# Graph attention on one core: gathered running sums against tiles of 128 sorted edges

## The chip, the cores and the metric

The kernel runs on one core of a Trainium2 chip. The metric is the time of one execution in microseconds of device time. The engines are called by the short names of the profile: PE is TensorE (PEld its weight loads), DVE is VectorE, ACT is ScalarE, POOL is GpSimd and SP is SyncE, which here only issues transfers.

## What is computed

The reference is a small graph network on 3125 nodes with 256 features and 50000 edges, sorted by their target node. Three layers of max pooling over edges and two mixtures of experts stand around the part that changes, the attention over edges with 8 heads of 32 features:

```python
h = (x @ W.T).reshape(n, H, D)
h_src, h_dst = h[src], h[dst]
alpha = jnp.einsum('ehd,hd->eh', h_src, a_src) + jnp.einsum('ehd,hd->eh', h_dst, a_dst)
enc = jax.nn.relu(edge_attr @ edge_W.T + edge_b).reshape(-1, H, D)
alpha = alpha + jnp.sum(enc * h_dst, axis=-1)
alpha = jnp.where(alpha >= 0, alpha, 0.2 * alpha)
amax = jax.ops.segment_max(alpha, dst, num_segments=n)
ex = jnp.exp(alpha - amax[dst])
denom = jax.ops.segment_sum(ex, dst, num_segments=n)
attn = ex / jnp.maximum(denom[dst], 1e-10)
out = jax.ops.segment_sum(h_src * attn[..., None], dst, num_segments=n)
```

## The kernel before, in words

The program is a row of stages: a prologue that loads and sorts out the edges, three calls of pool_layer, two mixtures (mixture, experts), and between the mixtures dense (the stage "heads", which writes head_table, 272 numbers per node: 256 features and two scores for each of 8 heads) and attention. Each stage clears its semaphores on POOL when it ends.

The 50000 edges lie in partition-major order: partition p holds 392 consecutive edges. pool_layer walks the 392 columns. POOL gathers the source rows of one column with one indirect transfer (L1059) into a ring of 7 or 8 groups of 7 columns, DVE takes the running maximum (L1095), SP stores each group to DRAM (L1218), and POOL waits for the store of the group whose slots it reuses. Beside it PE multiplies the 25 blocks of nodes by the first half of the weights and then idles until the columns are done. At the end the rows of each node's last edge are gathered back.

attention walks the same columns in rounds of two groups of 4. POOL gathers for each column the target rows and the source rows (L1445, 2 x 392 transfers). ACT copies the indices, the edge attributes and the source rows (L1387 to L1406) and takes the exponentials (L1410, L1411). PE encodes the edges (L1484). DVE multiplies encoding and target row (L1530), reduces by head (L1546), runs the maximum over columns (L1570), weighs the source rows (L1538), and carries a running weighted sum from column to column, fading it when the maximum grows (L1555, L1559). SP stores the states (L1664). All engines loop over 49 rounds with hardware loops. In the tail the ends of the 128 partitions are joined by turns on PE and scans on DVE (L1606 to L1637), the joined rows are scattered back (L1456), the state at each node's last edge is gathered (L1463, 25 transfers), divided by its sum and added to x.

## Time and profile before

| what | value |
|---|---|
| median of 3 runs | 4000.12 us (3999.91 to 4002.92) |
| the profiled execution | 4000.42 us |
| its span, first to last instruction | 3998.6 us |
| mean granted TensorE clock over the span | 0.622 |
| HBM traffic | 154 GB/s over the span |

### The profile page before, as it was taken

To read this page: it belongs to the slowest core of one execution; us is meant where nothing else is said; L and a number is where in the kernel's file an instruction comes from. 1 tells how busy PE (TensorE), PEld (TensorE's weight loads), DVE (VectorE), ACT (ScalarE), POOL (GpSimd) and SP (SyncE) were. 2 spreads that over 40 slices of the span, in tenths; PEclk is the share of its full clock that TensorE was granted. 3 is DMA by queue.
4 is the path that set the end of the run, shared out by engine and by line. 5 is a ranking of instruction groups with operands and counts; after the bars stand their busy time and mean duration, and the time that the engine had idled before them with its cause. 6 is when DMAs were issued, how large, how long until landed. Compare 5 with 4: busy or idle time off the path is not lost. (4 is left out here: it accounts for less than half of the span.)

```text
span 3998.6 us, 37717 instructions
## 1 busy us (share of the span) xinstructions
PE 1695.8 (42%) x8184; PEld 1223.5 (31%) x8184; DVE 1825.4 (46%) x4948; ACT 681.9 (17%) x2106; POOL 2330.7 (58%) x2404
## 2 busy tenths in 40 slices
PE   3540008300037200033899954333333333139995
PEld 2320005100023100023899941111111111039995
DVE  4334434333354333366000045777777777651223
ACT  2114411000002000011333321111111111011110
POOL 3777766777757777751222207777777777503331
PEclk8555556555565555565999975555555555559997
DMA  4666654666644666631313334555555555315434
GB/s 121 204 204 207 208 194 162 209 206 204 203 146 160 204 203 209 207 113 44 116 58 100 99 99 138 163 158 163 163 157 163 159 161 163 95 47 175 144 109 123
DMA packets 204759, 615.93 MB, mean 154 GB/s; under 512 B 53446, under 2 KB 75860, under 8 KB 204290
## 3 DMA queue, kind: packets, MB, share of 16 engines
q0 software_dynamic: 111552, 309.31, 27.4%
q1 hardware_dynamic: 79316, 286.86, 18.9%
q10 hardware_dynamic: 13806, 18.84, 1.9%
q8 instruction: 28, 0.46, 0.0%
q14 instruction: 57, 0.47, 0.0%
HBM read 366.76 MB, written 248.06 MB: 154 GB/s over the span
## 5 line engine op out<-in xcount | busy, mean ns | idle before, releaser
L1059 POOL DMA_INDIRECT sb_layer_state<-dram_table,sb_src_at x1176 | 1144.0, 973 | 438.3 <-issue 437.4
L1095 DVE SCALAR_TENSOR_TENSOR sb_layer_state<-sb_layer_state,sb_keep_neg 128x256 f32<-128x256 f32 x1173 | 570.0, 486 | 935.3 <-DMA sb_layer_state<-dram_table,sb_src_at 858.5
L1445 POOL DMA_INDIRECT sb_att_at_dst<-dram_head_table,sb_att_dst_slot x392 | 386.2, 985 | 203.7 <-issue 118.8
L1445 POOL DMA_INDIRECT sb_att_at_src<-dram_head_table,sb_att_src_slot x392 | 392.8, 1002 | 119.4 <-issue 104.8
L1984 PEld LDWEIGHTS ps_L_ffn_h<-sb_new,sb_L_ffn_w_in 128*128 128x128 f32 x3840 | 451.4, 193 | 9.6 <-issue 1.9
L1984 PE MATMUL ps_L_ffn_h<-sb_new,sb_L_ffn_w_in 128*128 128x128 f32 x3840 | 452.6, 277 | 2.4 <-ACT sb_new L2028 2.4
L2134 POOL DMA_INDIRECT dram_L_ffn_rows_out<-sb_new,sb_L_ffn_place x120 | 118.0, 983 | 493.7 <-DVE sb_new L2081 282.3
L1484 PE MATMUL ps_att_e<-sb_encode,sb_att_group_t 48*128 48x512 f32 x392 | 352.4, 1075 | 22.2 <-ACT sb_att_group_t L1398 20.9
L1182 PE MATMUL ps_layer_y<-sb_ident,sb_layer_state 128*128 128x128 f32 x6 | 2.1, 448 | 840.2 <-DVE sb_layer_state L1095 840.2
L1996 PE MATMUL ps_L_ffn_o<-sb_L_ffn_w_out,sb_new 128*128 128x256 f32 x1408 | 323.4, 379 | 0.0
L1478 PE MATMUL ps_att_g<-sb_ident,sb_att_edge_group 128*48 128x128 f32 x49 | 18.7, 381 | 618.9 <-PEq L1476 618.9
L1996 PEld LDWEIGHTS ps_L_ffn_o<-sb_L_ffn_w_out,sb_new 128*128 128x128 f32 x1408 | 258.3, 190 | 30.3
L1182 PEld LDWEIGHTS ps_layer_y<-sb_ident,sb_layer_state 128*128 128x128 f32 x6 | 0.9, 203 | 841.7 <-DVE sb_layer_state L1095 841.7
L1478 PEld LDWEIGHTS ps_att_g<-sb_ident,sb_att_edge_group 128*48 128x48 f32 x49 | 5.7, 116 | 693.5 <-PEq L1476 693.5
L2081 DVE TENSOR_TENSOR sb_new<-ps_L_ffn_o,sb_L_ffn_b 128x256 f32<-128x256 f32 x56 | 23.8, 424 | 395.9 <-PE ps_L_ffn_o L1996 395.9
L2129 POOL DMA_INDIRECT sb_new<-dram_L_ffn_x_table,sb_L_ffn_node x120 | 115.4, 962 | 138.5 <-issue 117.4
L1049 ACT COPY sb_layer_x_t<-ps_layer_x 128x256 f32<-128x256 f32 x75 | 27.9, 372 | 982.6 <-PE ps_layer_x L1195 982.6
L1484 PEld LDWEIGHTS ps_att_e<-sb_encode,sb_att_group_t 48*128 48x128 f32 x392 | 121.6, 325 | 190.3 <-issue 187.4
L2071 DVE TENSOR_TENSOR sb_new<-sb_cur,ps_L_ffn_h 128x512 f32<-128x512 f32 x64 | 44.0, 687 | 281.9 <-ACT sb_cur L2039 281.9
L1555 DVE TENSOR_TENSOR sb_att_faded<-sb_att_state,sb_att_decay 128x264 f32<-128x264 f32 x392 | 170.0, 434 | 0.1
L1559 DVE TENSOR_TENSOR sb_att_state<-sb_att_faded,sb_att_part 128x264 f32<-128x264 f32 x392 | 167.0, 426 | 0.1
L1175 PE MATMUL ps_layer_y<-sb_L_gnn_Wm,sb_layer_x_t 128*128 128x256 f32 x300 | 155.7, 674 | 10.4 <-ACT sb_layer_x_t L1036 2.2
(326 smaller groups left out, 2883.4 us busy)
## 6 DMA issues: line engine op xcount, KB each, us to landing
dram_states<-sb_layer_state SPq DMA_DIRECT2D x165, 896.0 KB, 4.4
dram_head_states<-sb_att_state SPq DMA_DIRECT2D x98, 544.0 KB
sb_L_ffn_w_in<-in_L_ffn_w_dram SPq DMA_DIRECT2D x38, 512.0 KB
sb_layer_state<-dram_table,sb_src_at POOLq DMA_INDIRECT x1176, 3.0
sb_L_ffn_w_in<-in_L_ffn_W_dram SPq DMA_DIRECT2D x11, 1024.0 KB
sb_L_ffn_w_out<-in_L_ffn_W_dram SPq DMA_DIRECT2D x11, 1024.0 KB
sb_L_ffn_w_out<-in_L_ffn_w_dram SPq DMA_DIRECT2D x19, 512.0 KB
dram_table<-sb_cur SPq DMA_DIRECT2D x10, 640.0 KB, 2.9
```

The source lines that it names most:

```text
L1059: pool.indirect_dma_start(out=state[:, c % U, :], out_offset=None, in_=table, in_offset=bass.IndirectOffsetOnAxis(ap=g.src_at[:, c:c + 1], ...
L1095: dve.scalar_tensor_tensor(out=state[:, c % U, :], in0=state[:, (c - 1) % U, :], scalar=g.keep_neg[:, c:c + 1], in1=state[:, c % U, :], op ...
L1175: pe.matmul(ps_y[:, b % 2, 0:D], x_t[:, b % 2, j * P:(j + 1) * P], weights[:, j, :], start=(j == 0), stop=False)
L1445: pool.indirect_dma_start(out=rows[:, k, :], out_offset=None, in_=table, in_offset=bass.IndirectOffsetOnAxis(ap=slot[:, k:k + 1], axis=0))\
L1484: last = pe.matmul(ps_e[:, k:k + 2, :].rearrange("p a f -> p (a f)"), group_t[:], g.encode[:, k:k + 2, :].rearrange("p a f -> p (a f)"), s ...
L1555: och.mark(dve.tensor_tensor(faded[:], by_head(state[:, (k - 1) % U, 0:A]), decay[:, oh, j, :].unsqueeze(2) .broadcast_to([P, H, HD + 1]), ...
L1559: och.mark(dve.tensor_tensor(by_head(state[:, k, 0:A]), faded[:], part[:, oh, H * j:H * (j + 1), :], ALU.add))
L1984: last = pe.matmul(ps_h[:, s, (j * HC + c) * P:(j * HC + c + 1) * P], w_in[:, k, j, half, c * P:(c + 1) * P], row_t[:, s, half * P:(half + ...
L1996: last = pe.matmul(ps_o[:, s, 0:D], act_t[:, s, c * P:(c + 1) * P], w_out[:, k, c, :], start=(c == 0), stop=(c == HC - 1))
L2071: dve.tensor_tensor(act_t[:, s, :], gate_t[:, s, :], ps_h[:, s, HC * P:2 * HC * P], ALU.mult)\
L2129: pool.indirect_dma_start(out=row[:, t % 2, :], out_offset=None, in_=m.x_table, in_offset=bass.IndirectOffsetOnAxis(ap=m.node[:, t:t + 1], ...
L2134: pool.indirect_dma_start(out=m.rows_out, in_=out[:, (t - 3) % 2, :], in_offset=None, out_offset=bass.IndirectOffsetOnAxis(ap=m.place[:, t ...
```

## The change

The attention no longer walks columns of partition-major edges. The sorted edges are cut into windows of 128, and a window is taken once for each block of 128 nodes that it touches: 416 tiles of 128 edges within one block, 8 to a batch, 52 batches. The target rows of a tile are then rows of one block, which lies in SBUF (rows, loaded once by SP), and a matmul with a 0/1 matrix (spread) brings them to the edges. Sums over the edges of one node within a tile are a second matmul with a 0/1 matrix (hot). Only source rows are gathered. The maximum over a node's edges is two scans (upward and downward) over a turned score matrix. The states are joined over tiles in the tail, and for each node the row of its last tile is gathered.

The tables that this needs are made in earlier stages: in pool_layer 2 (windows) ACT writes the edges by window to DRAM, with some twelve transfers and waits between them, and POOL gathers 104 x 4 windows at the end of the layer; in pool_layer 3 (tables) DVE works out local node numbers, flags and three bf16 parts of the edge attributes, ACT stores them, and PE turns indices. These pieces are hooked into the loop of DVE at groups 3 and 10 of layer 2 and at groups 2, 4 to 6 and 9 of layer 3. The ring of groups is 7 in all layers. The head weights are laid out so that each head has its 32 features and one score side by side. The edge encoding is a matmul in bf16 over 30 rows (three parts of attribute and weight).

The 0/1 matrix spread is built on ACT in two passes over 128 x 1024: the distance |node - partition|, then Relu(1 - distance).

```diff
+            @block.gpsimd
+            def _(pool):
+                for t in range(TILES):
+                    if t >= SLOTS and t % 4 == 0:
+                        pool.wait_ge(weighed, (t - SLOTS) // 4 + 1)
+                    pool.indirect_dma_start(
+                        out=at_src[:, t % SLOTS, :], out_offset=None, in_=table,
+                        in_offset=bass.IndirectOffsetOnAxis(ap=g.tile_src[:, t:t + 1], axis=0))\
+                        .then_inc(at_quad(t // 4)[0].sem, 16)
...
+                def front(p, blocks):
+
+                    i, j = p // PAIRS, p % PAIRS
...
+                    if p >= 1:
+                        pe.wait_ge(enc_taken, p)
+                    for t in range(2):
+                        at = P * (2 * j + t)
+                        end = pe.matmul(ps_e[:, t * D:(t + 1) * D], stack[:, i % 2, at:at + P], g.encode[:], start=True, stop=True)
+                    end.then_inc(encoded, 1)
+                    if p >= 2:
+                        pe.wait_ge(prod_done, p - 1)
...
+                        end = pe.matmul(ps_h[:, 2 * (p % 2) + t, 0:A], spread[:, i % 2, at:at + P],
+                                        rows[:, ds(blocks[2 * j + t], 1), :].rearrange("p a f -> p (a f)"), start=True, stop=True)
+                    end.then_inc(expanded, 1)
...
+                def sums(k):
+
+                    pe.wait_ge(weighed, k + 1)
+                    pe.wait_ge(hot_built, k + 1)
+                    for t in range(4 * k, 4 * k + 4):
+                        if t >= 2:
+                            pe.wait_ge(evicted, t - 1)
+                        pe.matmul(ps_sum[:, t % 2, 0:W], hot[:, k % 2, t % 4, :], part[:, k % 4, t % 4, :],
+                                  start=True, stop=True).then_inc(summed, 1)
...
+                for s in range(BATCHES + 3):
+                    if s < BATCHES:
+                        _, blocks = nc.values_load_multi_w_load_instructions(
+                            g.tile_block[0:1, B * s:B * (s + 1)], engines=[mybir.EngineType.PE], min_val=0, max_val=NB - 1)
+                        front(PAIRS * s, blocks)
+                    if s >= 3:
+                        sums(QUADS * (s - 3) + 1)
+                    if 1 <= s <= BATCHES:
+                        turn_scores(s - 1)
+                    if s < BATCHES:
+                        front(PAIRS * s + 1, blocks)
+                        front(PAIRS * s + 2, blocks)
+                    if 1 <= s <= BATCHES:
+                        turn_back(s - 1)
+                    if 2 <= s <= BATCHES + 1:
+                        sums(QUADS * (s - 2))
+                    if s < BATCHES:
+                        front(PAIRS * s + 3, blocks)
...
+                def build_spread(i):
+
+                    act.wait_ge(nodes_in[i % 2], 16 * (i // 2 + 1))
+                    if i >= 2:
+                        act.wait_ge(expanded, PAIRS * (i - 1))
+                    act.activation(spread[:, i % 2, :], nodes[:, i % 2, :], ACT.Abs, bias=other[:, 0:1], scale=1.0)\
+                       .then_inc(distance_built, 1)
+                    act.wait_ge(distance_built, i + 1)
+                    act.activation(spread[:, i % 2, :], spread[:, i % 2, :], ACT.Relu, bias=g.ones[:, 0:1], scale=-1.0)\
+                       .then_inc(spread_built, 1)
...
+                    if s < BATCHES:
+                        positive(PAIRS * s)
+                    if s >= 3:
+                        evict(QUADS * (s - 3) + 1)
+                    if s < BATCHES:
+                        positive(PAIRS * s + 1)
+                    if s + 1 < BATCHES:
+                        build_spread(s + 1)
+                    if s < BATCHES:
+                        positive(PAIRS * s + 2)
+                    if 1 <= s <= BATCHES:
+                        raise_scores(s - 1)
+                        send_parts(s - 1)
+                    if 2 <= s <= BATCHES + 1:
+                        evict(QUADS * (s - 2))
+                    if s < BATCHES:
+                        positive(PAIRS * s + 3)
...
+                for s in range(BATCHES + 2):
+                    new, last, old = s < BATCHES, 1 <= s <= BATCHES, s >= 2
+                    if last:
+                        finish_scores(s - 1)
                     if new:
...
+                        product(PAIRS * s)
+                    if last:
+                        scan_up(s - 1)
+                    if new:
+                        product(PAIRS * s + 1)
+                    if last:
+                        scan_down(s - 1)
+                    if last:
+                        argue(s - 1)
+                    if new:
+                        reduce_quad(QUADS * s)
+                    if last:
+                        cut_tops(s - 1)
                     if old:
...
+                        weigh(QUADS * (s - 2))
+                        build_hot(QUADS * (s - 2))
                     if new:
...
+                        product(PAIRS * s + 2)
+                        product(PAIRS * s + 3)
+                    if old:
+                        weigh(QUADS * (s - 2) + 1)
+                        build_hot(QUADS * (s - 2) + 1)
                     if new:
...
+                        reduce_quad(QUADS * s + 1)
```

In these pieces positive is the Relu of the encoding (two tiles, 128 x 512), product the multiplication of encoding and target row (two tiles, 128 x 528), reduce_quad its sum by head (four tiles), weigh the multiplication of the source rows of four tiles by their exponentials (128 x 1024), build_hot the comparison that makes hot (128 x 512), evict the copy of four sums from PSUM (128 x 272 each), raise_scores the Exp and send_parts two small copies. SP loads for each batch the node numbers (spread to 128 partitions), three pieces of the edge attributes and the flags, and stores the states of the batch four steps earlier.

## Rows read from the trace of the kernel before

**Rows 1.** The page's busy times, shares of the span and instructions.

```profile
PE 1695.8 (42%) x8184; PEld 1223.5 (31%) x8184; DVE 1825.4 (46%) x4948; ACT 681.9 (17%) x2106; POOL 2330.7 (58%) x2404
```

**Rows 2.** Windows (length, busy PE, PEld, DVE, ACT, POOL, clock, DMA): layer 2, loop, tail.

```profile
640.00:1163.00 523.00, 97.88 (x206) 49.60 (x204) 192.19 (x397) 16.91 (x52) 387.66 (x399) 0.50 0.60 198
...
2407.00:3440.00 1033.00, 371.08 (x441) 127.22 (x441) 748.36 (x2254) 183.00 (x585) 778.96 (x784) 0.50 0.52 158
3440.00:3502.00 62.00, 3.19 (x12) 1.80 (x12) 30.71 (x44) 1.00 (x5) 35.03 (x27) 0.50 0.25 70
```

**Rows 3.** Groups of the loop: line, operation, count, busy, mean ns, idle before.

```profile
L1445 POOL DMA_INDIRECT sb_att_at_src<-dram_head_table,sb_att_src_slot x392 | 392.8, 1002 | 119.4 <-issue 104.8 <-POOLq L1441 14.6
...
L1406 ACT COPY sb_att_kept<-sb_att_at_src 128x1024 f32<-128x1024 f32 x97 | 101.4, 1046 | 183.1 <-DMA sb_att_at_src<-dram_head_table,sb_att_src_slot 178.1
```

**Rows 4.** Waits of the loop: total us, times, longest.

```profile
DVE sb_att_score L1529 <- DMA sb_att_at_src<-dram_head_table,sb_att_src_slot: 282.7, 97, 13.3
```

**Rows 5.** Timeline of DVE in the loop: start, duration.

```profile
2815.42 1.22 DVE L1530 SCALAR_TENSOR_TENSOR sb_att_prod<-ps_att_e,sb_att_at_dst 128x1024 f32<-128x1024 f32 x1
2816.55 1.22 DVE L1538 TENSOR_TENSOR sb_att_part<-sb_att_kept,sb_att_part 128x1024 f32<-128x1024 f32 x1
...
2817.77 1.21 DVE L1546 TENSOR_REDUCE sb_att_prod_sum<-sb_att_prod 128x32 f32<-128x1024 f32 x1
```

**Rows 6.** Timeline of the attention's tail.

```profile
3439.94 0.43 DVE L1559 TENSOR_TENSOR sb_att_state<-sb_att_faded,sb_att_part 128x264 f32<-128x264 f32 x1
...
3440.90 0.41 DVE L1606 TENSOR_TENSOR_SCAN sb_att_top_runs<-sb_cont_neg,ps_att_g 8x128 f32<-8x128 f32 x1 [0.53 <-PE ps_att_g L1491]
...
3449.57 7.50 POOL L1456 DMA_INDIRECT dram_head_states<-sb_att_end_row,sb_first_end  x1 [4.57 <-DVEq L1638]
```

**Rows 7.** Durations of single lines: ns minimum/median/maximum, starts, form.

```profile
L1049 ACT COPY sb_layer_x_t<-ps_layer_x x75: 372/372/374, 601.5 to 1779.4; 128x256 f32<-128x256 f32 x75
...
L948 ACT ACTIVATE sb_cur<-sb_x,sb_norm_neg_mean x8: 492/492/493, 2363.9 to 2366.7; 128x256 f32<-128x256 f32 x8
...
L2039 ACT ACTIVATE sb_cur<-ps_L_ffn_h x64: 597/603/603, 3606.2 to 3952.6; 128x512 f32<-128x512 f32 x64
...
L2071 DVE TENSOR_TENSOR sb_new<-sb_cur,ps_L_ffn_h x64: 686/687/690, 3606.9 to 3953.2; 128x512 f32<-128x512 f32 x64
```

**Rows 8.** Timeline of PE in the stage heads, at the full clock.

```profile
2386.98 1.08 PE L1271 MATMUL ps_heads_y<-sb_L_gnn_W,sb_heads_x_t 128*128 128x272 f32 x4
...
2388.12 1.08 PE L1271 MATMUL ps_heads_y<-sb_L_gnn_W,sb_heads_x_t 128*128 128x272 f32 x4
```

**Rows 9.** The clock: timeline of PE in layer 3, then windows as above.

```profile
1749.10 1.92 PE L1209 MATMUL ps_layer_y<-sb_L_gnn_Wm,sb_layer_x_t 128*128 128x256 f32 x4
...
1751.23 1.92 PE L1209 MATMUL ps_layer_y<-sb_L_gnn_Wm,sb_layer_x_t 128*128 128x256 f32 x4
...
1753.37 1.07 PE L1209 MATMUL ps_layer_y<-sb_L_gnn_Wm,sb_layer_x_t 128*128 128x256 f32 x4
...
1781.00:1782.00 1.00, 1.00 (x5) 0.55 (x3) 1.00 (x5) 0.00 (x0) 0.00 (x0) 1.00 0.00 0
1784.00:1785.00 1.00, 0.00 (x0) 0.00 (x0) 1.00 (x6) 0.00 (x0) 0.00 (x0) 0.59 0.00 0
1898.00:1899.00 1.00, 0.74 (x11) 0.53 (x8) 0.22 (x2) 0.00 (x0) 0.00 (x0) 1.00 0.00 0
1903.00:1904.00 1.00, 0.00 (x0) 0.00 (x0) 0.00 (x0) 0.68 (x1) 0.32 (x1) 0.82 0.00 0
1765.00:1770.00 5.00, 4.82 (x24) 3.15 (x23) 5.00 (x20) 1.40 (x4) 3.78 (x5) 1.00 0.33 95
```

**Rows 10.** Timeline of ACT in the first mixture: a register load before the activation.

```profile
2134.37 2.17 ACT L2042 ACTIVATE sb_new<-ps_L_ffn_h,sb_L_ffn_b 128x128 f32<-128x128 f32 x8 [0.50 <-issue]
```

**Rows 11.** Groups of layer 2: columns as in rows 3.

```profile
L1059 POOL DMA_INDIRECT sb_layer_state<-dram_table,sb_src_at x392 | 381.2, 973 | 132.8 <-issue 132.5 <-DMA dram_states<-sb_layer_state 0.3
L1095 DVE SCALAR_TENSOR_TENSOR sb_layer_state<-sb_layer_state,sb_keep_neg 128x256 f32<-128x256 f32 x391 | 189.9, 486 | 317.9 <-DMA sb_layer_state<-dram_table,sb_src_at 292.5 <-DVEq L1092 13.4
```

More of the change, by code:

```diff
@@ L26 @@
 BIG = 1e38
+TILES = 416
+WINDOW = 5 * P + 1
 MAGIC = 12582912.0
@@ L974, in pool_layer @@
 @staged
-def pool_layer(g, name, table, states, x, weights, bias, product, residual, out, next_table=None, moments=False, first=False):
+def pool_layer(g, name, table, states, x, weights, bias, product, residual, out, next_table=None, moments=False, first=False, windows=False, tables=False):
     nc = g.nc
     COLS = 7
-    RING = 7 if first else 8
+    RING = 7
     U = COLS * RING
@@ L1024, in pool_layer @@
             COUNT_FROM, HALVES_A_GROUP = 22, 2
+        if windows:
+            g.tiles.begin_windows(ctx)
+        if tables:
+            g.tiles.begin_tables(ctx)
         with nc.Block() as block:
@@ L1042, in _ @@
                     act.wait_ge(g.weights.small, g.weights.n_small)
+                if windows:
+                    g.tiles.windows_act(act)
+                if tables:
+                    g.tiles.tables_act(act)
                 for b in range(NB):
@@ L1179, in _ @@
                     counting.add_up(pe, ps_count)
+                if tables:
+                    g.tiles.tables_pe(pe)
                 pe.wait_ge(reached, EC)
@@ L1233, in pool_layer @@
     ends_stored.base += 16
+    if tables:
+        g.tiles.q.base += 64
 @staged
@@ new lines, in attention @@
+    got = g.dma_counts[0:6]
+    ends_got, firsts_got, firsts_stored = g.dma_counts[6], g.dma_counts[7], g.dma_counts[8]
+    last_got = g.dma_counts[0:2 * R]
+    quads = TILES // 4
+    at_quad = lambda k: (got[k % 6], 64 * (k // 6 + 1))
+    for k in range(6):
+        got[k].made = 64 * len(range(k, quads, 6))
+    ends_got.made, firsts_got.made, firsts_stored.made = 64, 64, 64
+    states_v = states.rearrange("(t j) f -> j t f", j=P)
+    slots = lambda first, n: slice(first % SLOTS, first % SLOTS + n)
@@ new lines, in attention @@
+        rows = sb("rows", [P, NB, A])
+        at_src = sb("at_src", [P, SLOTS, W])
+        spread = sb("spread", [P, 2, B * P])
+        nodes = sb("nodes", [P, 2, B * P], BF16)
+        stack = sb("stack", [30, 2, B * P], BF16)
+        flags = sb("flags", [B * H, 2, 2, P + 1])
+        score = sb("score", [P, 2, B, H])
+        other = sb("other", [P, 1])
+        flat = lambda tile: tile[:].rearrange("p b f -> p (b f)")
+        cur, new, spare = flat(g.cur), flat(g.new), g.edge_flat[:]
+        state = cur[:, 0:2 * B * W].rearrange("p (s t f) -> p s t f", s=2, t=B)
@@ new lines, in _ @@
+                pe.wait_ge(ends_got.sem, ends_got.at(64))
+                pe.wait_ge(parts_in, QUADS * BATCHES)
+                n = QUART
+                cut = [(0, P), (P, P), (2 * P, H)]
+                for k in range(4):
+                    end = pe.transpose(ps_b[0:H, n * k:n * (k + 1)], at_src[0:n, k, A:W], g.ident[0:n, 0:n])
+                end.then_inc(to_dve, 1)
+                for j, (at, m) in enumerate(cut):
+                    for k in range(4):
+                        end = pe.transpose(ps_h[0:m, j, n * k:n * (k + 1)], at_src[0:n, k, at:at + m], g.ident[0:n, 0:n])
@@ new lines, in _ @@
+                end.then_inc(ends_turned, 1)
+                pe.wait_ge(to_pe, 2)
+                pe.wait_ge(evicted, TILES)
+                for a, place in ((0, (ps_sum[:, 0, :], ps_sum[:, 1, :], ps_e)), (1, (ps_h[:, 0, :], ps_h[:, 1, :], ps_h[:, 2, :]))):
+                    for j, (at, m) in enumerate(cut):
+                        end = pe.matmul(place[j][0:m, 0:TILES], g.head_of[:, at:at + m], faded[:, a, :], start=True, stop=True)
+                    end.then_inc(to_dve, 1)
+                pe.wait_ge(to_pe, 4)
@@ L1671, in attention @@
         q.base, q.made = q.base + q.made, 0
-    for q in stored:
-        q.base += 16 * ROUNDS
 class Mixture:
```

790 lines of the change are left out of this document (498 added, 292 removed).

## The prediction

> **What bounds the kernel now.** I read the page's busy line first: GpSimd (POOL) is the busiest engine, 2330.7 us, and no engine is full [rows 1]. So I cut the run into stages: the loop of the attention lies between 2407 and 3440, 1033 us, its tail takes 62 us more, and TensorE's clock is 0.50 in both [rows 2]. POOL executes 784 instructions in it [rows 2], gathers all, for source and target rows in turn; those for source rows take 1002 ns each with 0.3 us before them, mostly "issue" [rows 3]. One every 1.3 us fills the loop: 784 x 1.3 = 1019. The waits say the same: VectorE (DVE) waits 282.7 us for the row that comes last [rows 4]. So the loop is paced by the number of indirect gathers; DVE, busy 748 of 1033 us, is second.
>
> **The change part by part.** All sums stand against the profiled execution, 4000.42 us (span 3998.6); the median of the three runs is 0.3 below it, which I neglect.
>
> *Gathers.* 784 become 416, since target rows are no longer gathered but spread by a matmul. At 1.3 us that is 541 us, 10.4 us per batch of 8 tiles. If that were still the pace, the loop would give back nearly half. But with 24 slots POOL may run up to three batches ahead, so I ask what the other engines need for one batch.
>
> *VectorE.* A pass over 1024 elements takes 1.22 us and the next starts 1.13 us later, so neighbours overlap by 0.08 [rows 5]; 512 elements take 0.69 [rows 7]; the scan of 128 elements takes 0.41 [rows 6]. One batch has four products of 528 (0.70), two reductions of 1056 (1.24), two weighings of 1024 (1.22), two 0/1 matrices of 512 (0.69), two scans and four small ones (0.2): 10.7 less 16 overlaps, about 9.6 us.
>
> *ScalarE.* Four Relu of 512 (0.60), eight evictions of 272 (0.39, from 0.372 for 256), one Exp and two small copies (0.8), and the two passes of 1024 for the spreading matrix. A copy of 1024 takes 1.05 [rows 3]; a pass with a bias column takes 0.49 against 0.37 for 256 [rows 7], so a pass is 1.17, and since the second waits for the first, both take 2.3. Sum 8.6 us. The Trainium skill, "ScalarE: Activation LUTs", section "Rules for kernel authors", advises VectorE rather than ScalarE for relu and the like. The rows in float32 have 1.05 against 1.22 for 1024 elements, so the trace does not bear it out for this type; followed, it would put one pass, some 1.1 us, on the engine that lies on the path below.
>
> *TensorE.* At the full clock two float32 matmuls of 272 columns and two turns repeat every 1.14 us [rows 8]: 0.47 us a matmul if the turns take 0.2. A pair of tiles ("front": two bf16 encodings of 256 columns, two float32 spreads of 264) is then about 1.1 us (no row has the encoding's shape; it lies between nothing and the 0.47 of float32, and I take 0.1, since one pass of bf16 stands against the two records of a float32 matmul), and a quad of sums 2.1 us (four matmuls; with two PSUM banks the third waits for ScalarE's eviction of the first). A batch: 4 x 1.1 + 2 x 2.1 + turns 0.4 = 9 us. At half the clock the same pair repeats every 2.1 us [rows 9]: front 2.25, quad 3.8, batch 17.
>
> *The order.* No engine alone needs more than 10.4 us at the full clock, but their programs are written out and run in order, and DVE and TensorE hand over to each other. I follow one step from the matrix for the odd quad, the last thing DVE does before the last reduction. TensorE: odd sums, score turn, front 1, with hand-overs, 2.1 + 0.1 + 1.1 + 0.25 = 3.55. DVE: product 1, down scan, subtraction, reduction, cut, weighing, matrix, 4.66 less overlaps, plus one wait of its own: 4.4. TensorE: even sums (they wait for that matrix) and front 3 (queued behind them): 2.1 + 1.1 + 0.25 = 3.45. DVE: product 3, weighing, matrix for the odd quad: 2.45. Then again. Sum 13.9 us, with nothing in parallel that shortens it; DVE idles about 4 us of it, POOL and ScalarE more. ScalarE's two passes fall where TensorE waits for DVE, and could grow by 1.3 us before the even sums wait for them: I cost them at nothing; with that cover gone each further microsecond counts 52 times.
>
> *The clock.* Between front 2 and the even sums TensorE has about 3.4 us with only two tiny turns in it. After work ended the clock fell to 1.2 GHz within 2 to 5 us (work ended by 1782, fallen after 1784; ended by 1899, fallen after 1903). It rose to 2.4 GHz some 4.3 us after dense matmuls began: four records took 1.92 at 1749.10 and 1.07 at 1753.37 [rows 9]. So I take it that the clock falls in three steps of four, and that the even sums and most of front 3 then run at half: + 1.7 + 0.6 = 2.3 us, on average + 1.7. In the rest of the step matmuls and short waits alternate as in the stretch at 1765, which kept 1.00 [rows 9].
>
> *Register loads.* TensorE's sequencer now loads eight block numbers per step. The nearest row is one load on ScalarE, inside 0.50 us of "issue" [rows 10]. Eight cost from 0.5 us (one transfer) to 4; they lie before front 0, which has 1.4 us to spare, so 0 to 2.6 is on the path. I take 0.4, nearest the low end, since the transfer is one.
>
> Step: 13.9 + 1.7 + 0.4 = 16.0 us. 50 full steps are 800. Around them: the load of 3.4 MB of target rows before the first spread, 13 us (the same 13 us stand at the head of the old loop, where 8 gathers must land), two filling steps 21, three emptying 22: 56. Loop 856 against 1033: - 177.
>
> *The tail.* From the last state to the scatter the old chain took 9.1 us (3440.36 to 3449.57) [rows 6]. The new one: store landing 3, four gathers and their landing 7.6, turns, copy and scan of 416 columns and three subtractions 4, Exp 1, six matmuls of 416 columns at half the clock 8.4 less 1.5 beside DVE, three multiplies and three scans of 416 3.8, sixteen turns 4.5, the join on 1056 elements 5: 36, so + 27. Three more scatters: + 3.8. The first scatter still sits beside the long add of the bias (7.50) [rows 6], the 25 last gathers stay. + 31.
>
> *Layers 2 and 3.* The tables are built under 392 gathers per layer, where DVE waits [rows 2, 11]. A group of 7 gathers takes 9.3 us, DVE's part of it 3.4. DVE will wait at group 10 of layer 2 for a chain of small DMAs on ScalarE's queue, and at group 9 of layer 3 for TensorE, behind the 25 products: up to 20 us. Behind that wait SP's stores queue, and behind those POOL's gathers, but the ring of 7 groups covers some 55 us. Cost 0; without cover, up to 20. Four gathers on POOL at the end of layer 2 (5 us) lie beside DVE's end of the layer. SP issues six transfers per step instead of four per 16 edge columns: 2 us of 16. More semaphores to clear, and small fills on POOL less one: 0 to 4, I take 2.
>
> Sum: 4000.4 - 177 + 31 + 2 = 3856 us.
>
> **Rivals.**
> *The clock holds* (chance 0.25). The two turns keep it up, or the gap is shorter. Then the step is 14 to 14.9: 3751 to 3801. For it: 25 us at 1.00 under a similar mixture [rows 9]. Against: the gap.
> *Serial overheads are larger* (0.15): register loads, addresses from registers, or code fetched late for a program that is no longer a loop: step 17 to 18.7, 3906 to 3991.
> *Slower: the clock never rises* (0.10). In the loop now it stays at 0.50 though TensorE is busy 371 of 1033 us, and under layer 2's gathers it stays there too [rows 2]. If it does so here, each quad costs 3.8 and each front 2.25: 13.9 + 2 x (1.7 + 1.15) = 19.6 us, loop 1036, time 4036. The point where slower begins is a step of 18.9. Against: the even sums, front 3 and front 0 follow each other closely, float32 matmuls over 128 rows like those at 1749, after which it rose [rows 9].
> *Gathers stay the pace* (0.05): the hand-overs overlap more than I found, step 10.4 to 13.7, down to 3576.
>
> **The numbers.** Forecast, clock falling in most steps, step 15 to 17: 0.45, 3806 to 3906. The range 3745 to 3985 takes in the holding clock and nearly all of the overheads; the slow clock and the pace of the gathers, 0.15, stay out. A measurement of this kernel tells 0.2%, 8 us, from no change. Faster: 0.45 + 0.25 + 0.15 + 0.05 less a little for overheads beyond 18.7: 0.89. Same 0.01, slower 0.10.
>
> **What would show it.** In the changed profile: 416 gathers with POOL waiting some 5 us per batch for DVE; DVE about 60% busy with its longest waits before products 1 and 3, released by TensorE; a mean clock in the loop near 0.8, falling once a step. Wrong if ScalarE ends the waits of products or sums, if the step is below 13.7, or if the layers' gather stages grow by more than 5 us.

## The result and the profile after

The changed kernel takes 3909.43 us (median of 4 runs, 3907.92 to 3911.91) against 4000.01 beside it: a ratio of 0.9774, 95% interval 0.9757 to 0.9791, 91 us faster. The forecast was 3856, the range 3745 to 3985. The profiled execution took 3907.92 us (span 3904.7).

The busy line of the page after the change, to be held against [rows 1]:

```profile
PE 2025.0 (52%) x10027; PEld 1491.3 (38%) x10027; DVE 1630.3 (42%) x3580; ACT 924.8 (24%) x2406; POOL 1982.0 (51%) x2054
```

The windows of the kernel after, columns as in [rows 2]: layer 2, the loop of the attention, its tail.

```profile
640.00:1163.00 523.00, 98.93 (x210) 50.79 (x210) 197.62 (x419) 20.74 (x55) 388.57 (x401) 0.50 0.62 202
...
2406.00:3317.00 911.00, 685.65 (x2236) 387.89 (x2236) 527.58 (x834) 420.52 (x884) 413.41 (x416) 0.79 0.51 152
3317.00:3409.00 92.00, 15.86 (x44) 7.01 (x44) 38.59 (x51) 3.09 (x6) 44.35 (x37) 0.51 0.23 65
```

The loop takes 911 us instead of 1033 (- 122), the tail some 92 instead of 62 (+ 30), the stages ahead of the attention end 2 us earlier (first gather of the loop at 2405.77 instead of 2407.60), and layer 2 has the same 523 us. That sums to - 94 in the span; nothing else moved. POOL and DVE do much less in the loop, PE almost twice as much and ACT more than twice, at a clock of 0.79 instead of 0.50.

Some names for what follows. Front 0 to 3 are the four pairs of tiles of a batch on PE (L1731, then L1737), product 0 to 3 the same pairs on DVE (L1911). The even sums are those of a batch's first four tiles, the odd sums those of its last four (L1764); the even and the odd matrix (L1971) are the 0/1 matrices hot that they wait for. A turn is a transposition of scores on PE (L1746, L1754).

A step of the loop (8 tiles) takes 17.07 us, the same to 0.01 us from the fourth step to the last. Here is one, by the timeline of PE in the kernel after (start, duration, engine, line, work, idle time before it and who ended that):

```profile
2801.03 0.37 PE L1731 MATMUL ps_att_e<-sb_encode,sb_att_stack 30*128 30x256 bf16 x2 [0.20 <-issue]
2801.34 1.16 PE L1737 MATMUL ps_att_h<-sb_att_rows,sb_att_spread 128*128 x4
2803.41 2.36 PE L1764 MATMUL ps_att_sum<-sb_new,sb_cur 128*128 128x272 f32 x8 [0.92 <-DVE sb_new L1963]
2805.60 0.27 PE L1746 MATMUL ps_att_b<-sb_ident,sb_att_score 128*64 128x128 f32 x1
2805.81 0.39 PE L1731 MATMUL ps_att_e<-sb_encode,sb_att_stack 30*128 30x256 bf16 x2
2806.13 1.16 PE L1737 MATMUL ps_att_h<-sb_att_rows,sb_att_spread 128*128 x4
2807.22 0.39 PE L1731 MATMUL ps_att_e<-sb_encode,sb_att_stack 30*128 30x256 bf16 x2
2807.53 1.16 PE L1737 MATMUL ps_att_h<-sb_att_rows,sb_att_spread 128*128 x4
2810.17 0.31 PE L1754 MATMUL ps_att_b<-sb_ident,sb_edge_rows 64*128 64x64 f32 x2 [1.48 <-DVE sb_edge_rows L1957]
2811.87 3.96 PE L1764 MATMUL ps_att_sum<-sb_new,sb_cur 128*128 128x272 f32 x8 [1.39 <-DVE sb_new L1963]
2815.76 0.60 PE L1731 MATMUL ps_att_e<-sb_encode,sb_att_stack 30*128 30x256 bf16 x2
2816.30 1.60 PE L1737 MATMUL ps_att_h<-sb_att_rows,sb_att_spread 128*128 x4
2818.32 0.26 PE L1731 MATMUL ps_att_e<-sb_encode,sb_att_stack 30*128 30x256 bf16 x1 [0.43 <-issue]
```

And the same step by the timeline of DVE:

```profile
2800.87 0.71 DVE L1911 TENSOR_TENSOR sb_new<-ps_att_h,sb_edge_rows 128x528 f32<-128x528 f32 x1 [5.55 <-PE ps_att_h L1737]
...
2802.62 0.69 DVE L1971 TENSOR_TENSOR sb_cur<-sb_tile_node,sb_ramp 128x512 f32<-128x512 f32 x1
...
2807.32 0.71 DVE L1911 TENSOR_TENSOR sb_new<-ps_att_h,sb_edge_rows 128x528 f32<-128x528 f32 x1 [0.99 <-PE ps_att_h L1737]
...
2811.09 0.68 DVE L1971 TENSOR_TENSOR sb_cur<-sb_tile_node,sb_ramp 128x512 f32<-128x512 f32 x1
...
2817.93 0.71 DVE L1911 TENSOR_TENSOR sb_new<-ps_att_h,sb_edge_rows 128x528 f32<-128x528 f32 x1 [5.55 <-PE ps_att_h L1737]
```

The two engines take turns. DVE: product 3 to the odd matrix, 2.44 us (2800.87 to 2803.31). PE: odd sums, turn, front 1, 4.01. DVE: product 1 to the even matrix, 4.45 (2807.32 to 2811.77). PE: even sums and front 3, 6.16, after which product 3 of the next step starts at 2817.93. Between front 2 (ended 2808.69) and the even sums PE has two small turns to do. The odd sums record 2.36 us and the even ones 3.96: the clock falls in that gap, and does so in every step (the even sums record 3.96 or 3.97 in each of steps 6 to 45). Two windows of that gap, columns as in [rows 2], with the clock third from the right:

```profile
2809.00:2810.00 1.00, 0.00 (x0) 0.00 (x0) 1.00 (x3) 0.73 (x3) 0.00 (x0) 1.00 0.13 52
2811.00:2812.00 1.00, 0.13 (x1) 0.17 (x1) 1.00 (x3) 0.00 (x0) 0.57 (x1) 0.50 0.39 127
```

The tail, timelines of ACT, POOL and DVE after the change: the last copies of sums, the first gather, the first scatter, the first of the last gathers, and the first work of the next stage. (In the kernel before, that stage's first such row starts at 3502.11.)

```profile
3315.96 0.84 ACT L1850 COPY sb_cur<-ps_att_sum 128x272 f32<-128x272 f32 x2 [0.36 <-PE ps_att_sum L1764]
...
3322.81 0.98 POOL L1699 DMA_INDIRECT sb_att_at_src<-dram_head_states,sb_row_last  x1 [37.07 <-DMA dram_head_states<-sb_cur]
...
3355.18 7.50 POOL L1705 DMA_INDIRECT dram_head_states<-sb_att_at_src,sb_row_first  x1 [22.34 <-DVEq L2051]
...
3368.51 0.98 POOL L1714 DMA_INDIRECT sb_att_at_src<-dram_head_states,sb_sum_row  x1 [1.95 <-DMA dram_head_states<-sb_att_at_src,sb_row_first]
...
3408.39 1.08 DVE L1145 BATCH_NORM_STATS2 sb_stats<-sb_x 128x6 f32<-128x256 f32 x3 [0.55 <-PEq L1648]
```

From the last state (3316.80) to the scatter it is 38.4 us, against 9.1 in [rows 6]; from there to the next stage 53.2 against 52.5.

### The profile page after: what moved, and what is told of

Same layout as the page of the kernel before. It is cut to its first block and busy times, and to the rows that moved or that the text cites. A ratio compares the mean times of both kernels' runs of the same rounds, so it can differ in the third digit from the quotient of the medians.

```text
span 3904.7 us, 37126 instructions
## 1 busy us (share of the span) xinstructions
PE 2025.0 (52%) x10027; PEld 1491.3 (38%) x10027; DVE 1630.3 (42%) x3580; ACT 924.8 (24%) x2406; POOL 1982.0 (51%) x2054
## 5 line engine op out<-in xcount | busy, mean ns | idle before, releaser
L1689 POOL DMA_INDIRECT sb_att_at_src<-dram_head_table,sb_tile_src x416 | 413.6, 994 | 548.8 <-DVE sb_new L1963 369.8
L1764 PE MATMUL ps_att_sum<-sb_new,sb_cur 128*128 128x272 f32 x832 | 327.5, 546 | 115.4 <-DVE sb_new L1963 107.1
L1911 DVE TENSOR_TENSOR sb_new<-ps_att_h,sb_edge_rows 128x528 f32<-128x528 f32 x208 | 146.1, 702 | 354.3 <-PE ps_att_h L1737 354.1
L1764 PEld LDWEIGHTS ps_att_sum<-sb_new,sb_cur 128*128 128x128 f32 x832 | 185.5, 253 | 224.3 <-DVE sb_new L1963 139.3
L1737 PE MATMUL ps_att_h<-sb_att_rows,sb_att_spread 128*128 x832 | 269.4, 450 | 0.0
L1850 ACT COPY sb_cur<-ps_att_sum 128x272 f32<-128x272 f32 x416 | 160.7, 386 | 329.4 <-PE ps_att_sum L1764 322.0
L1737 PEld LDWEIGHTS ps_att_h<-sb_att_rows,sb_att_spread 128*128 128x128 f32 x832 | 161.9, 217 | 74.2 <-issue 55.1
L2428 ACT COPY sb_new<-ps_L_ffn_t 128x256 f32<-128x256 f32 x120 | 44.7, 372 | 538.3 <-PE ps_L_ffn_t L2369 538.3
```

What stands on the lines that cost most here:

```text
L1689: pool.indirect_dma_start(out=at_src[:, t % SLOTS, :], out_offset=None, in_=table, in_offset=bass.IndirectOffsetOnAxis(ap=g.tile_src[:, t: ...
L1737: end = pe.matmul(ps_h[:, 2 * (p % 2) + t, 0:A], spread[:, i % 2, at:at + P], rows[:, ds(blocks[2 * j + t], 1), :].rearrange("p a f -> p ( ...
L1764: pe.matmul(ps_sum[:, t % 2, 0:W], hot[:, k % 2, t % 4, :], part[:, k % 4, t % 4, :], start=True, stop=True).then_inc(summed, 1)
L1850: act.copy(state[:, i % 2, t % B, :], ps_sum[:, t % 2, 0:W]).then_inc(evicted, 1)
L1911: dve.tensor_tensor(prod[:, j:j + 2, :], ps_h[:, j:j + 2, 0:A], renc[:, p % 2, :, :], ALU.mult).then_inc(prod_done, 1)
```

## The experiments

Ten kernels, each an edit of the changed one, numbered as their labels are (no E4). Ratios are against the kernel before on the same chip; the changed kernel has 0.9774. A step is the time from one product 1 to the next.

**E1: fill the gap ahead of the even sums.**

```diff
+                def keep_up(s, n):
+                    if s >= 2:
+                        pe.wait_ge(evicted, B * (s - 2))
+                        for t in range(n):
+                            pe.matmul(ps_sum[:, t % 2, 0:2 * P], g.ident[:], rows[:, 0, 0:2 * P], start=True, stop=True)
...
                     if 1 <= s <= BATCHES:
+                        keep_up(s, 2)
                         turn_back(s - 1)
+                        keep_up(s, 3)
```

> The changed kernel, in which TensorE gets five float32 matmuls of 256 columns to do in its gap between front 2 and the even sums: two before the two turns, three behind them, into the two PSUM banks of the sums, which are empty there; nobody reads what they write. Theory (the clock falls in that gap in every step, and the even sums and the head of front 3 pay for it): the clock stays at 1.00 in the loop, the even sums record 2.4 us instead of 3.96 and front 3 1.55 instead of 2.2, so the step falls from 17.07 to about 15.0 us and the time by 50 x 2.1 = 105 us, to 3804 (3785 to 3825). Rival 1 (the step is long by hand-overs and waits ahead of each matmul, the clock is only a witness): nothing gained, and the five matmuls may push the even sums back by up to 0.5 us a step: 3909 to 3935. Rival 2 (it is the tiles' short matmuls that hold the clock down whatever fills the gap): clock still 0.5 in the even sums, 3909 to 4000, since the five matmuls then take twice as long.

Measured: 3921.98 us, ratio 0.9795 (0.9778 to 0.9811): no gain. The 8 us more than the change, by the ratios, lie within the two intervals; the step of E1's trace is longer, 17.36 us in the mean. Timeline of PE in E1 (its lines are shifted; L1771 are the sums):

```profile
2806.91 2.36 PE L1771 MATMUL ps_att_sum<-sb_new,sb_cur 128*128 128x272 f32 x8
...
2812.95 0.37 PE L1731 MATMUL ps_att_e<-sb_encode,sb_att_stack 30*128 30x256 bf16 x2 [2.28 <-issue]
...
2814.25 3.56 PE L1771 MATMUL ps_att_sum<-sb_new,sb_cur 128*128 128x272 f32 x8
```

The even sums did come down to 2.36 us. But now PE stands still for 2.28 us ahead of front 0, on nothing but "issue", and the odd sums, which had 2.36, need 3.56. The time was not saved but moved: from the even matrix to product 3 it is 3.90 us instead of 6.16, from the odd matrix to product 1 6.47 in the median instead of 4.01. The mean clock in the middle of the loop is 0.89 instead of 0.80, and the step is no shorter for it. By its number this is rival 1, but that rival left no room for the even sums at 2.36.

**E2: front 3 ahead of the even sums.**

```diff
+                    if s < BATCHES:
+                        front(PAIRS * s + 3, blocks)
                     if 1 <= s <= BATCHES:
                         turn_back(s - 1)
                     if 2 <= s <= BATCHES + 1:
                         sums(QUADS * (s - 2))
-                    if s < BATCHES:
-                        front(PAIRS * s + 3, blocks)
```

(and on ACT the Relu of front 3 ahead of the small copies)

> The changed kernel with one thing moved in TensorE's order: front 3 stands before the two turns and the even sums instead of behind them (and ScalarE's Relu for it before the small copies and the evictions). Theory (the step is a serial loop of DVE and TensorE in which front 3 sits behind the even sums, and the gap ahead of these is where the clock falls): front 3 fills the gap, so the clock holds, and product 3 no longer waits for the even sums at all; DVE runs from the even 0/1 matrix to the odd one without a stop (3.2 us instead of 8.6), TensorE does even sums, front 0 and odd sums behind each other. Step 12.5 us (12 to 13.3), time 3909 - 50 x 4.6 = 3680 (3650 to 3725). Rival (gathers or ScalarE's two passes or DVE's own work pace the loop and the order is a detail): step above 15.5, over 3830. Rival (the order helps but the clock still falls): step 14.3 to 15, 3770 to 3810.

Measured: 3933.41 us, ratio 0.9826 (0.9810 to 0.9843), 21 us slower than the change by the ratios. Only the first rival's "over 3830" takes this number in, and none of what it names (gathers, ScalarE, DVE) is what PE waits for. Timeline of PE in E2:

```profile
2807.44 2.36 PE L1764 MATMUL ps_att_sum<-sb_new,sb_cur 128*128 128x272 f32 x8 [0.55 <-issue]
2813.45 0.58 PE L1731 MATMUL ps_att_e<-sb_encode,sb_att_stack 30*128 30x256 bf16 x2 [3.65 <-issue]
2813.96 2.13 PE L1737 MATMUL ps_att_h<-sb_att_rows,sb_att_spread 128*128 x4
2815.88 3.32 PE L1764 MATMUL ps_att_sum<-sb_new,sb_cur 128*128 128x272 f32 x8
```

3.65 us of standing still ahead of front 0. What PE's sequencer (the part that works off its queue, waits, and hands matmuls to the array) does there is told by the view of one line, L1770, the load of the eight block numbers, in E2 (durations in ns, minimum/median/maximum):

```profile
L1770 PEldq FUSED_REGOPS  x312: 146/146/151, 2511.5 to 3183.8; - x156
L1770 PEldq SEQ_ASSERT  x312: 18/18/19, 2511.7 to 3184.0; - x156
L1770 PEldq TENSOR_LOAD <-sb_tile_block x40: 1097/1916/2110, 2510.2 to 3198.2; - x40
```

One load of 1.9 us in the median, then for each of the eight numbers a bounds check (a register operation and an assertion). So the register work is a second limit on PE's queue. In the changed kernel that work is done while PE still works off even sums and front 3 at the half clock, and front 0 starts only 0.43 us late (the last row of the first timeline), which nothing waits for. Made faster, the sums uncover it, and in that standstill the clock falls: front 0's spreads record 2.13 us for 1.16, the odd sums 3.32 for 2.36. E7 tests this.

**E3: half of the gathers left out.**

```diff
+                    if t >= SLOTS and t % 2:
+                        continue
                     pool.indirect_dma_start(
```

(and the counts that wait for them)

> The changed kernel with half of the gathers of source rows left out from the fourth batch on (every other tile keeps the row set that is already in its slot, so the output is not the attention of these edges). Theory (gathers no longer pace the loop): the same time within 8 us, 3901 to 3917. Rival (gathers still pace it, or their traffic slows the other queues): four gathers less at 1.25 us a step, down to 3650; a part of that if they pace only some steps.

Measured: 3911.09 us, ratio 0.9774 (0.9757 to 0.9790), the change's own. The gathers do not pace the loop any more. POOL's waits for DVE between 2500 and 3250 are 539.4 us in E3 and 319.5 in the changed kernel; first the row of E3, then that of the changed kernel:

```profile
POOL sb_att_at_src L1691 <- DVE sb_new L1965: 539.4, 88, 6.2
```

```profile
POOL sb_att_at_src L1689 <- DVE sb_new L1963: 319.5, 88, 3.7
```

**E5: no register loads, in the changed kernel's own order.**

```diff
-                        _, blocks = nc.values_load_multi_w_load_instructions(
-                            g.tile_block[0:1, B * s:B * (s + 1)], engines=[mybir.EngineType.PE], min_val=0, max_val=NB - 1)
+                        blocks = [(B * s + t) * NB // TILES for t in range(B)]
```

> The changed kernel with TensorE's eight register loads a step left out: the block of each tile is a constant (spread evenly over the 49 blocks, so the output is that of other target rows), and no matmul takes its address from a register. Theory (the loads lie ahead of front 0, which has over 1.4 us to spare, but the address from a register costs some of the 'issue' ahead of the spreads of fronts 1 and 3, which are on the path): 0.1 to 0.5 us a step, 3885 to 3905. Rival (the register loads hold up TensorE on the path): 1 to 2 us a step, 3805 to 3860. Rival (they cost nothing): 3901 to 3917.

Measured: 3911.61 us, ratio 0.9770 (0.9754 to 0.9787): nothing. Timeline of PE in E5, front 3's spreads and front 0's encodings:

```profile
2804.38 1.60 PE L1737 MATMUL ps_att_h<-sb_att_rows,sb_att_spread 128*128 128x264 f32 x4
2805.91 0.39 PE L1731 MATMUL ps_att_e<-sb_encode,sb_att_stack 30*128 30x256 bf16 x2
```

Front 0 follows front 3 at once, and the step stays at 17.07. Register work and addresses from registers cost the changed kernel nothing; the second rival holds.

E1, E2 and E5 leave a new theory: two limits of nearly the same length, of which one hides the other. E6 and E7 take both away.

**E6: E1 without the bounds checks.**

```diff
                             g.tile_block[0:1, B * s:B * (s + 1)], engines=[mybir.EngineType.PE], min_val=0, max_val=NB - 1,
+                            skip_runtime_bounds_check_because="blocks are built in range")
```

(on top of E1's edit; the kernel leaves out the test, at run time, that each block number lies in range)

> The kernel of E1 (five matmuls in TensorE's gap ahead of the even sums) without the bounds checks on the eight block numbers. In E1's trace the sequencer works eight times 0.28 us on them ahead of front 0, after the load of the registers, and TensorE stands still for 2.3 us; the clock then falls there instead. Theory (two limits of nearly the same length: the slow even sums, and the sequencer's register work, which the slow sums hide): with both gone front 0 starts 2.2 us earlier, no gap over 1.5 us is left, both quads of sums record 2.4 us, the step falls from 17.1 to about 15.0: 3804 (3785 to 3830). Rival (the clock falls once a step whatever fills the gaps, or the step has a third limit of 17 us, such as gathers, evictions or the store of the states): 3890 to 3925.

Measured: 3794.84 us, ratio 0.9492 (0.9476 to 0.9508). The window of E6's loop, columns as in [rows 2], with the clock (third number from the right) at 1.00:

```profile
2500.00:3150.00 650.00, 571.19 (x2329) 343.91 (x2328) 443.63 (x704) 351.89 (x748) 350.17 (x352) 1.00 0.60 177
```

Timeline of PE in E6: both quads of sums at 2.36, front 0 with no idle time before it.

```profile
2766.00 2.36 PE L1771 MATMUL ps_att_sum<-sb_new,sb_cur 128*128 128x272 f32 x8
...
2769.75 0.37 PE L1731 MATMUL ps_att_e<-sb_encode,sb_att_stack 30*128 30x256 bf16 x2
...
2772.34 2.36 PE L1771 MATMUL ps_att_sum<-sb_new,sb_cur 128*128 128x272 f32 x8 [1.13 <-DVE sb_new L1973]
```

The step is 14.80 us throughout. Of its four pieces only the one from the even matrix to product 3 has changed, 3.90 us instead of 6.16; the other three are the changed kernel's to 0.01 us. So the fall of the clock costs 17.07 - 14.80 = 2.27 us a step; 50 steps make 114 us, and 115 were measured.

**E7: E2 without the bounds checks** (the two edits shown).

> The kernel of E2 (front 3 ahead of the two turns and the even sums) without the bounds checks on the eight block numbers. Theory: in E2 front 0 stood 3.65 us behind the even sums, 2.3 of them the checks and the rest the register load; without the checks it starts at the latest 1.4 us behind them, the clock holds, and from there odd sums, turn and front 1 take 2.4 + 0.2 + 1.4: product 1 comes 13.7 us after the one before. Time 3909 - 50 x 3.35 = 3740 (3715 to 3780). If the clock still falls in the 1.4 us: step 15.3 to 15.7, 3820 to 3840. Rival (a third limit of 17 us): 3890 to 3935.

Measured: 3728.69 us, ratio 0.9323 (0.9307 to 0.9339), step 13.45 in the median. Timeline of PE in E7:

```profile
2767.84 0.37 PE L1731 MATMUL ps_att_e<-sb_encode,sb_att_stack 30*128 30x256 bf16 x2 [1.41 <-issue]
```

The standstill went from 3.65 to 1.41 us: eight checks were 2.24, 0.28 each, and what is left is the load. The time lies in the range of the theory. With front 3 out of the turn-taking, and the clock up most of the time (0.94 from 2500 to 3080; three steps still take some 15 us), the order is worth another 66 us against E6.

**E8: two more passes on ScalarE.**

```diff
+                    for k in range(2):
+                        act.wait_ge(distance_built, 3 * i + 2 + k)
+                        end = act.activation(spread[:, i % 2, :], spread[:, i % 2, :], ACT.Relu)
+                        end.then_inc((distance_built, spread_built)[k], 1)
```

(and the counts that wait for them)

> The changed kernel with two more passes of 1024 elements on ScalarE behind the two that build the spreading matrix (a Relu of what is already 0 or 1, so nothing changes in it), 2.3 us a step more on that engine. Theory (the prediction's: ScalarE's passes have about 1.3 us to spare before the even sums wait for them; by the trace of the changed kernel 1.2: the Relu for front 2, the Exp and the two turns shift by 2.3 us, and the even sums that queue behind the turns by 1.1): 52 x 1.1 = 57 us, 3966 (3945 to 3990). Rival 1 (ScalarE's passes are on the path now): 52 x 2.3 = 120, 4030. Rival 2 (ScalarE has much more to spare): 3901 to 3917.

Measured: 3914.50 us, ratio 0.9787 (0.9771 to 0.9803): 5 us more, within the intervals, where 57 were expected; rival 2 holds. Timeline of PE in E8:

```profile
2769.84 0.33 PE L1754 MATMUL ps_att_b<-sb_ident,sb_edge_rows 64*128 64x64 f32 x2 [3.27 <-ACT sb_edge_rows L1831]
2770.10 3.38 PE L1764 MATMUL ps_att_sum<-sb_new,sb_cur 128*128 128x272 f32 x8
...
2773.95 2.13 PE L1737 MATMUL ps_att_h<-sb_att_rows,sb_att_spread 128*128 x4
```

The turns came 4.64 us after product 1 (2765.20) instead of 2.85 (2810.17 after 2807.32). But the even sums could not start before 4.55 anyway, and started at 4.90. The Exp came 2.18 us later (4.29 after product 1 instead of 2.11) and the sums 0.35, so ScalarE has about 1.8 us to spare there, not 1.2: in the changed kernel the turns waited for DVE's L1957, not for ScalarE, and stood 1.4 us ahead of the sums. The 0.35 us that were left over did not add up over the steps. In this step the sums record 3.38 us instead of 3.96 but front 3's spreads 2.13 instead of 1.60, and most steps take 17.35 us; about every third takes 16.5, and the mean is 17.08. What makes those steps shorter was not tried.

**E9: the matrix in one comparison on VectorE.**

```diff
-                    act.activation(spread[:, i % 2, :], nodes[:, i % 2, :], ACT.Abs, bias=other[:, 0:1], scale=1.0)\
...
-                    act.activation(spread[:, i % 2, :], spread[:, i % 2, :], ACT.Relu, bias=g.ones[:, 0:1], scale=-1.0)\
...
+                    dve.tensor_scalar(spread[:, i % 2, :], nodes[:, i % 2, :], g.part_index[:, 0:1], None, ALU.is_equal)\
+                       .then_inc(spread_built, 1)
...
                         product(PAIRS * s + 2)
+                    if s + 1 < BATCHES:
+                        build_spread(s + 1)
+                    if new:
                         product(PAIRS * s + 3)
```

> The changed kernel with the spreading matrix built by one comparison on VectorE, in the 5.5 us in which it waits for TensorE ahead of product 3, instead of the two passes on ScalarE. Theory (ScalarE's two passes cost nothing here, and VectorE's one pass lies in its idle time): the same time within 8 us, 3901 to 3917; the pass takes 0.6 to 1.2 us. Rival (the two passes on ScalarE hold up fronts or sums): 1.1 to 2.3 us a step less, 3790 to 3855. Rival (VectorE is short of time): slower by up to 1.2 us a step, 3970.

Measured: 3909.94 us, ratio 0.9779 (0.9763 to 0.9796): nothing. Timeline of DVE in E9:

```profile
2760.71 0.73 DVE L1965 TENSOR_SCALAR sb_att_spread<-sb_att_nodes,sb_part_index 128x1024 f32<-128x1024 bf16 x1
2766.34 0.71 DVE L1897 TENSOR_TENSOR sb_new<-ps_att_h,sb_edge_rows 128x528 f32<-128x528 f32 x1 [4.89 <-PE ps_att_h L1737]
```

The pass takes 0.73 us, and DVE's wait behind it is shorter by about as much (4.89 for 5.55). By E8 and E9 it makes no difference to the time, in this order and with the clock falling once a step, on which engine the 0/1 matrix is built, or whether in two passes. With the clock held it was not tried.

**E10 and E11: on to a faster version.** E10 starts from E7 and moves front 1 and the score turn ahead of the odd sums too:

```diff
                         front(PAIRS * s, blocks)
-                    if s >= 3:
-                        sums(QUADS * (s - 3) + 1)
+                    if s < BATCHES:
+                        front(PAIRS * s + 1, blocks)
                     if 1 <= s <= BATCHES:
                         turn_scores(s - 1)
+                    if s >= 3:
+                        sums(QUADS * (s - 3) + 1)
                     if s < BATCHES:
-                        front(PAIRS * s + 1, blocks)
                         front(PAIRS * s + 2, blocks)
```

with product 1 ahead of the up scan on DVE, and ACT's two passes parted and its Relus moved ahead to match.

> E7 (3728.7 us, step 13.44) with TensorE's order turned further: front 1 and the turn of the scores stand ahead of the odd sums too, on VectorE product 1 ahead of the up scan, and ScalarE's two passes are parted so that each lies in a wait of ScalarE. Theory (with the clock held, what is left is the sum of the hand-overs, and they go when each front runs a stage ahead of its product): TensorE becomes the bound, with 4 fronts of 1.45, 2 quads of sums of 2.3, turns 0.5 and 1.4 us of standing still for the register load: step 12.3, time 3729 - 50 x 1.1 = 3672 (3645 to 3700). Rival (VectorE and TensorE still wait for each other somewhere): step 13 to 13.5, 3707 to 3735. Rival (gathers pace it again at 8 x 1.25 to 1.45 us): step 10.4 to 11.6, and no less.

E11 loads two steps' numbers at once:

```diff
+                        if s % 2 == 0:
+                            _, pair = nc.values_load_multi_w_load_instructions(
+                                g.tile_block[0:1, B * s:B * (s + 2)], engines=[mybir.EngineType.PE], min_val=0, max_val=NB - 1,
+                                skip_runtime_bounds_check_because="blocks are built in range")
+                        blocks = pair[B * (s % 2):B * (s % 2 + 1)]
```

> The same as E10, with the block numbers of two steps loaded at once, every other step (16 registers). Theory (TensorE is the bound there, and the load stands still for about 1.4 us however many numbers it brings): 0.7 us a step less than E10, step 11.6, about 3637 (3610 to 3670). Rival (the load's time goes by the number of registers): as E10, within 8 us. Rival (gathers or VectorE are the bound by then): less than 15 us below E10.

Measured: E10 3688.84 us, ratio 0.9227 (0.9212 to 0.9243); E11 3686.30, ratio 0.9217 (0.9202 to 0.9232). They beat the kernel before by 7.7 and 7.8% and the change by 5.6 and 5.7%; between the two there is no difference clear of the intervals. E10's time lies in the range of its theory, but what comes last is not TensorE alone. The steps are no longer alike: 11.6 to 14.2 us in E10, mean 12.65. The waits of DVE in E10's loop show what comes last now:

```profile
DVE sb_att_score L1936 <- DMA sb_att_at_src<-dram_head_table,sb_tile_src: 62.6, 24, 3.6
DVE sb_new L1918 <- PE ps_att_h L1737: 44.3, 54, 2.1
```

The gathers are back as a pace: POOL's group in E10's loop, the gathers of source rows, has a mean of 1205 ns, where the changed kernel's had 997:

```profile
L1689 POOL DMA_INDIRECT sb_att_at_src<-dram_head_table,sb_tile_src x349 | 420.5, 1205 | 131.4 <-issue 100.5 <-DVE sb_new L1970 30.9
```

Eight of those with their 0.3 of issue are 12.0 us, and of these 550 us POOL waits only 30.9 for DVE. E11's number fits two of its rivals, so its trace has to choose: the load of sixteen numbers, and DVE's wait for the gathers.

```profile
L1771 PEldq TENSOR_LOAD <-sb_tile_block x22: 1101/1811/2747, 2519.2 to 3045.0; - x22
DVE sb_att_score L1938 <- DMA sb_att_at_src<-dram_head_table,sb_tile_src: 79.5, 31, 3.8
```

Sixteen numbers take no longer than eight (median 1.81 us, 1.86 in E10), with half as many loads, so the time does not go by the number of registers. PE's "issue" ahead of fronts fell from 48.8 to 30.1 us in that window, and DVE's wait for gathers rose from 62.6 to 79.5: what the load gave back went to the gathers, and the last rival holds. Why a gather takes longer there was not tried.

## Why the prediction was right, and where its size was off

The sign and the mechanism held: the loop went from the number of gathers (E3) to turn-taking between DVE and PE, with the clock falling in the gap ahead of the even sums (E6), and part of the gain went back in the tail. The signs that it named are there: DVE is busy 58% of the loop (527.58 of 911 us), its longest waits stand ahead of products 1 and 3 and end with PE, and the mean clock is 0.79 with one fall a step. POOL waits 7.3 us a batch for DVE (319.5 in 750 us), not 5. The forecast gain was 144 us, the measured one 91. Nearly all of the 53 us between are 50 steps of 1.07; the other terms miss by up to 4 us each and nearly cancel. What failed is the size of two terms of the step, TensorE's pieces and the clock; a third was too high.

- **TensorE, mis-sized, the larger miss.** A front "is then about 1.1 us" took 0.1 for the two encodings. From one front's encoding to the next it is 1.41 (2805.81 to 2807.22), 0.31 of it the encodings. With the sums and hand-overs PE's two parts are 4.01 and, with the clock up, 3.90 in E6 (2765.90 to 2769.80), not 3.55 and 3.45: + 0.9.
- **The clock, mis-sized.** "The clock falls in three steps of four", so "on average + 1.7". The price of one fall, 2.3, was right: E6 shows 2.27. But it falls in every step, as the gap of 3.2 us ahead of the even sums (2808.69 to 2811.87) comes back in every step: + 0.57.
- **Register loads.** 0.4 was put on the path; E5 shows 0: - 0.4. The sequencer's time, 0.92 us for the load and eight times 0.28, was inside the bounds of 0.5 to 4, but I did not see that it made a second limit just under the first. 16.0 + 0.9 + 0.57 - 0.4 = 17.07.
- **VectorE** was right: 4.45 and 2.44 for 4.4 and 2.45.
- **ScalarE** was right on the passes (nothing, E8 and E9), too low on the spare time (1.3 for about 1.8). The priced alternative was wrong: not "some 1.1 us, on the engine that lies on the path below" but 0.73 us in that engine's idle time. The Trainium skill, "ScalarE: Activation LUTs", section "Rules for kernel authors", has VectorE up to about three times faster in bf16 for relu, max, min, add and mul. It names no comparison, but the trace has the same engine ahead, by less: one comparison of 0.73 us (bf16 in, float32 out) stands against passes of 1.14 and 1.15. The 1.22 us that the prediction held against the page were passes over two float32 sources.
- **Around the loop**: 911 - 50 x 17.07 = 57 us, forecast 56.
- **The tail**: + 30, forecast + 31, with pieces that differ: the landing of the last states took 6.0 us (3316.80 to 3322.81), not 3, the rest of the join 32.4 for 33; the three scatters cost what was said, but the next stage starts 0.55 us after DVE's last addition (the last row of the tail), where it took 3.45 before.
- **Layers 2 and 3**: nothing, as said; DVE's busy time in layer 2 grew by 5 us, under the gathers. The 2 us for semaphores and fills are not seen: the stages ahead of the attention end 2 us earlier.

Two slips of reckoning change nothing in the forecast: VectorE's 10.7 us less 16 overlaps of 0.08 is 9.4, not 9.6, and 3751 belongs to a step of 13.9, where one of 14 gives 3756.

Of the rivals, "the clock holds" is what E6 makes: 3794.8, inside its 3751 to 3801. "Serial overheads are larger" has the interval in which the result fell (3906 to 3991); the forecast's own ends 3 us short of it. So the number came out inside the range only because the range reached over that rival, and the rival was not right either: the register loads and addresses that it named cost nothing (E5), code fetched late shows in no step (they are alike to 0.01 us from the fourth on), and the larger share of the step's excess over 13.9 was the clock's 2.27.

## What to carry to other kernels

Where two engines hand work to each other in written-out orders, add up one period and ask of each piece whether its inputs are there earlier: one front moved ahead and eight checks dropped took another 181 us here (E7), twice what the whole change had brought. A limit that is taken away without gain may have stood in front of another of the same length: look at what stands still next, and take both away before the first is called innocent. Read the length of the step beside the time and the clock: in E1 the mean clock rose to 0.89 with no gain, and in E8 a delay of 0.35 us a step did not show in the time. Register loads belong to the queue that runs them, with their checks; here they were hidden only as long as that engine's array still had work (hidden in the changed kernel, 3.65 us of standstill in E2).

## What the hardware showed beside that

The time of one register load on TensorE is not fixed: between 2500 and 3200 us eight numbers took 0.65 to 1.16 us in the changed kernel (median 0.92) and 1.10 to 2.11 in E2 (median 1.92). What sets it was not tried. The row of the changed kernel, to be held against that of E2:

```profile
L1770 PEldq TENSOR_LOAD <-sb_tile_block x41: 652/922/1161, 2507.7 to 3190.2; - x41
```

A fall of the clock can come back in every step of a loop whose step is the same to 0.01 us (17.07 in the changed kernel), and it follows the gap: filling one gap moved it to the next (E1, E2). It need not come inside the gap. In the changed kernel and in E2 it does, but in E1 the clock is 1.00 through the standstill of 2.28 us and front 0 behind it, and only 0.76 in the microsecond from 2814, in which the odd sums begin. In E7, where the standstill ahead of front 0 is 1.41 us, the mean clock was 0.94 (2500 to 3080).
